# A serial recurrence after a pixel stage: half of the pixel stage moved into the first two sweeps

## The diff under test

The halves are now made of pairs: half 0 is pairs 0 and 1, half 1 is pairs 2 and 3. `head` handles pairs 0 and 1 only (16 pieces). The 16 pieces of pairs 2 and 3 are done inside the first two sweeps (TD, DT) of half 0, one piece per group of 16 lines: PE makes four bands after the first and the third line of the group, ACT applies GELU and multiplies by 0.5, POOL does the whole inverse Haar transform and the addition of x by additions and subtractions of whole arrays, and DVE takes the statistics, 512 elements after each of the first four lines of the next group. z lies in a kept array, `late`; its first half is scratch for this work, and it becomes `res` afterwards, so the residual loads of half 0 wait until the late work and its group norm (between DT and RL) are done. The PE and ACT loops of TD and DT of half 0 are unrolled. The diff, cut to its core:

```diff
+        band_affine = keep("band_affine", [P, 4, BANDS])
+        epst = keep("eps_kept", [P, 1])
+        late = whole.enter_context(nc.sbuf_tensor("late", [P, PAIRS * PIX2], F32, side="right"))
...
-            z = sb("z", [P, PAIRS, PIX2])
+            z = late[:, :].rearrange("p (n x) -> p n x", n=PAIRS)
...
-    PIECES = PAIRS * CHUNKS
+    NOW = PAIRS // 2
+    PIECES = NOW * CHUNKS
...
-                            sp.dma_start(x1s[dx, :, k * XLINES:(k + 1) * XLINES, bh, p - SRUN + 1:p + 1, :],
+                            sp.dma_start(x1s[dx, :, k * XLINES:(k + 1) * XLINES, 0, 2 * bh:2 * bh + 2, :],
...
+    GROUP = 16
+    PIECES = STEPS // GROUP + 1
+    XROW = CHUNK * 4
+    XLINES = XROW // W
...
+        xc = part(XROW)
+        x1 = part(XROW)
+        g = part(BANDS * CHUNK).rearrange("p (n x) -> p n x", n=BANDS)
+        both = part(CHUNK)
+        c2 = part(BANDS * P).rearrange("p (n m) -> p n m", n=BANDS)
+        mat = part(3 * P).rearrange("p (n m) -> p n m", n=3)
+        x1_stats = part(2 * PIECES * 4 * BNF).rearrange("p (n f) -> p n f", f=BNF)
...
-            dst = out[2 * p + s].rearrange("c (i a) w -> a c i w", a=2)
+            dst = out[4 * s + 2 * (p % 2) + p // 2].rearrange("c (i a) w -> a c i w", a=2)
...
+            def load_x(u):
+                p, k = PAIRS // 2 + u // PIECES, u % PIECES
+                sp.dma_start(xc, x[p * P:(p + 1) * P, k * XROW:(k + 1) * XROW]).then_inc(xc_in, 16)
+
+            def store_x1(u):
+                pp, k = u // PIECES, u % PIECES
+                tile = x1.rearrange("p (h a j) -> p a h j", h=XLINES, a=2)
+                for bh in range(2):
+                    for dx in range(2):
+                        sp.dma_start(x1s[dx, :, k * XLINES:(k + 1) * XLINES, 1, 2 * bh + pp, :],
+                                     tile[bh * C:(bh + 1) * C, dx]).then_inc(x1_stored, 16)
+
             for s in range(HALVES):
                 if s == 0:
-                    for r in range(INFLIGHT):
-                        load_rows(0, r, r, None)
-                    with sp.Fori(0, LOADS // INFLIGHT - 1) as k:
-                        for r in range(INFLIGHT):
-                            load_rows(0, k * INFLIGHT + (INFLIGHT + r), r, k * 16 + 16)
+                    for k in range(LOADS):
+                        load_rows(0, k, k % INFLIGHT, 16 * (k // INFLIGHT) if k >= INFLIGHT else None)
+                        if k == 0:
+                            sp.dma_start(c2, w_c2).then_inc(consts_in, 16)
+                            sp.dma_start(mat[:, 0, :], mats[:, M_GN, :]).then_inc(consts_in, 16)
+                            sp.dma_start(mat[:, 1:3, :], mats[:, M_SEL0:M_SEL1 + 1, :]).then_inc(consts_in, 16)
+                            load_x(0)
+                    for u in range(2 * PIECES):
+                        sp.wait_ge(x1_ready, u + 1)
+                        if u + 1 < 2 * PIECES:
+                            load_x(u + 1)
+                        store_x1(u)
+                    sp.wait_ge(x1_stored, 2 * PIECES * 4 * 16)
+                    sp.wait_ge(gn_done, 1)
...
+            def late_work(u, spot):
+                duo, n = spot // 3, spot % 3
+                if n == 2:
+                    act.wait_ge(g_ready, BANDS * u + 2 * (duo + 1))
+                    mine = g[:, 2 * duo:2 * duo + 2, :]
+                    nc.scalar.activation(mine, mine, ACT.Copy, scale=0.5).then_inc(g_halved, 1)
+                    return
+                band = 2 * duo + n
+                if n == 0:
+                    act.wait_ge(bands_ready, 2 * u + duo + 1)
+                    if duo == 0 and u > 0:
+                        act.wait_ge(g_free, u)
+                nc.scalar.activation(g[:, band, :], bank[4 + band][:, :], ACT.Gelu,
+                                     bias=band_affine[:, 3, band:band + 1],
+                                     scale=band_affine[:, 2, band:band + 1]).then_inc(g_ready, 1)
+
             for s in range(HALVES):
-
-                with act.Fori(0, LOADS // INFLIGHT) as k:
-                    for r in range(INFLIGHT):
-                        act.wait_ge(rows_in[r], k * 16 + 16 * (s * LOADS // INFLIGHT + 1))
-                        rows = y[:, bass.ds(k * (INFLIGHT * LOADROWS * LINE) + r * LOADROWS * LINE, LOADROWS * LINE)]\
-                            .rearrange("p (h b j) -> p b h j", b=HB, j=W2)
-                        for b in range(HB):
-                            last = nc.scalar.activation(rows[:, b], rows[:, b], ACT.Identity,
-                                                        bias=gn2_bias[:, s, b:b + 1],
-                                                        scale=gn2_scale[:, s, b:b + 1])
-                        last.then_inc(rows_ready, LOADROWS)
+                if s == 0:
+                    for k in range(3):
+                        normalise(0, k)
+                    for u in range(PIECES):
+                        for spot in range(BANDS + 2):
+                            late_work(u, spot)
+                        for k in range(3 + 2 * u, min(5 + 2 * u, LOADS)):
+                            normalise(0, k)
...
+                    for n in range(STEPS - 1):
+                        for c in range(CHAINS):
+                            turn(H2 - 1 - (n + 1) // 2, n % 2, n % 2, c, n + (base + 2))
+                            spot = (n % GROUP - 3) * CHAINS + c
+                            if 0 <= spot < BANDS + 2:
+                                late_work(PIECES + n // GROUP, spot)
...
+            def late_bands(u, duo):
+                pixels = z[:, u // PIECES, u % PIECES * CHUNK:(u % PIECES + 1) * CHUNK]
+                if duo == 0 and u > 0:
+                    pe.wait_ge(g_ready, u * BANDS)
+                for n in range(2):
+                    last = nc.tensor.matmul(bank[4 + 2 * duo + n][:, :], c2[:, 2 * duo + n, :], pixels,
+                                            start=True, stop=True)
+                last.then_inc(bands_ready, 1)
+
+            def with_bands(sweep, group):
+                base = sweep * STEPS + 1
+                for j in range(min(GROUP, STEPS - group * GROUP)):
+                    for c in range(CHAINS):
+                        step(sweep, c, j % 2, group * GROUP + (base + j))
+                        if c == 1 and j in (1, 3):
+                            late_bands(sweep * PIECES + group, j // 2)
+
             for s in range(HALVES):
                 for sweep in range(SWEEPS):
+                    if s == 0 and sweep in (TD, DT):
+                        if sweep == TD:
+                            pe.wait_ge(consts_in, 48)
+                        for group in range(PIECES):
+                            with_bands(sweep, group)
+                        continue
+                    if s == 0 and sweep == LR:
+                        pe.wait_ge(gn_mv, 1)
+                        nc.tensor.matmul(bank[4][:, 0:2], mat[:, 0, :], gn_st[:, 0, :], start=True, stop=True)\
+                            .then_inc(gn_mean, 1)
+                        pe.wait_ge(gn_var, 1)
+                        for bh in range(2):
+                            for n in range(2):
+                                last = nc.tensor.matmul(bank[5][:, 4 * n + 2 * bh:4 * n + 2 * bh + 2], mat[:, 1 + bh, :],
+                                                        gn_st[:, n, :], start=True, stop=True)
+                        last.then_inc(gn_sel, 1)
...
+            def late_stats(number, j):
+                if j == 0:
+                    dve.wait_ge(x1_ready, number + 1)
+                last = nc.vector.bn_stats(x1_stats[:, bass.ds(number * 4 + j, 1), :],
+                                          x1[:, j * CHUNK:(j + 1) * CHUNK])
+                if j == 3:
+                    last.then_inc(stats_ready, 1)
+
+            def td_group(group, last_group):
+                for j in range(GROUP - 2 if last_group else GROUP):
+                    if j % 2 == 0:
+                        dve.wait_ge(rows_ready, group * GROUP + (j + 3))
+                    for c in range(CHAINS):
+                        r = row(group * GROUP + (j + 1), c)
+                        step(TD, c, j % 2, r, r, group * GROUP + (j + 1))
+                    if j < 4 and not (isinstance(group, int) and group == 0):
+                        late_stats(group - 1 if isinstance(group, int) else group + -1, j)
+
+            def dt_group(group, last_group):
+                for j in range(GROUP - 1 if last_group else GROUP):
+                    for c in range(CHAINS):
+                        if j > 0 or not (isinstance(group, int) and group == 0):
+                            dve.wait_ge(turned[c], group * GROUP + j)
+                        step(DT, c, j % 2, row(group * -GROUP + (H - 2 - j), c), fresh[:, c, j % 2],
+                             group * GROUP + (STEPS + 1 + j))
+                    if j < 4:
+                        late_stats(group + (PIECES - 1), j)
...
+                    for j in range(4):
```

(166 more changed lines are left out.)

38 lines of the change are left out of this document (25 added, 13 removed).

## What the kernel has to compute

```
x = x + L0(gn(x))     # gn: group norm, 32 groups per image
x = x + L1(gn(x))
# the end of L0, after batch statistics over all images:
h = gelu(batchnorm(conv1x1(z, w_c2, b_c2)))        # 4 bands x 64 channels, 64x64 pixels
ll, lh, hl, hh = bands of h
y00 = (ll+lh+hl+hh)*.5; y01 = (ll+lh-hl-hh)*.5     # inverse Haar, to 128x128 pixels
y10 = (ll-lh+hl-hh)*.5; y11 = (ll-lh-hl+hh)*.5
# L1: four sweeps, down (td), up (dt), right (lr), left (rl); each 127 steps:
new = x_i + relu(conv1d(prev, K))                  # 64 -> 64 channels, 9 taps along the line
```

## Where the time went without the edit

| what | value |
|---|---|
| time, median of 3 runs | 3038.06 us (3036.28 to 3038.9) |
| time of the profiled execution | 3037.44 us |
| its span in the profile | 3035.6 us |
| busy: PE, DVE, ACT, POOL | 2701.7, 1829.2, 712.9, 436.0 us |
| PE matmuls of the sweeps, line 1096 | 2274.1 us busy |
| granted TensorE clock, mean | 0.945 |

### Profiler output for the unedited kernel

One profiled execution on the slowest core, in us unless ns is written; L12 is line 12 of the kernel. 1 busy time (PEld: TensorE's weight loads), 2 busy tenths in 40 slices (PEclk: granted clock), 3 DMA queues, 4 the chain that ended last, 5 costly groups with the idle time before them and its releaser, 6 DMA issues. The chain is left out here.

```text
span 3035.6 us, 60624 instructions
## 1 busy us (share of the span) xinstructions
PE 2701.7 (89%) x22094; PEld 2464.2 (81%) x22094; DVE 1829.2 (60%) x4928; ACT 712.9 (23%) x1585; POOL 436.0 (14%) x297
## 2 busy tenths in 40 slices
PE   4679855528999999999999997999999999999994
PEld 1235422208999999999999997999999999999994
DVE  7698499993444444466666665444444466666665
ACT  2498322216000555300000003300455500000000
POOL 0086377750000000000000500000000000000400
PEclk9789877758999999999999998999999999999997
DMA  8300177779500000000000836740000000000475
GB/s 342 133 1 1 50 214 213 211 195 256 80 0 0 0 0 0 0 0 0 0 0 0 160 61 191 186 65 0 0 0 0 0 0 0 0 0 0 96 125 111
DMA packets 513307, 204.26 MB, mean 67 GB/s; under 512 B 408048, under 2 KB 506608, under 8 KB 506992
## 3 DMA queue, kind: packets, MB, share of 16 engines
q1 hardware_dynamic: 428784, 182.78, 23.0%
q10 hardware_dynamic: 84480, 20.98, 3.2%
HBM read 136.59 MB, written 67.11 MB: 67 GB/s over the span
## 5 line engine op out<-in xcount | busy, mean ns | idle before, releaser
L1096 PE MATMUL bank<-line,taps 128*128 128x128 f32 x20320 | 2274.1, 274 | 33.7 <-DVE line L1131 32.0
L1096 PEld LDWEIGHTS bank<-line,taps 128*128 128x128 f32 x20320 | 2273.3, 191 | 34.4 <-DVE line L1131 32.3
L1119 DVE SCALAR_TENSOR_TENSOR line<-bank,y 128x128 f32<-128x128 f32 x2032 | 675.2, 332 | 1060.4 <-PE bank L1096 1057.2
L1121 DVE SCALAR_TENSOR_TENSOR y<-bank,y 128x128 f32 (+1 forms) x1520 | 565.8, 372 | 0.0
L1064 ACT ACTIVATE y<-fresh 64x128 f32 (+1 forms) x1024 | 325.4, 318 | 681.0 <-DVE fresh L1121 675.0
L966 POOL TENSOR_TENSOR y<-y,res 128x1024 f32<-128x1024 f32 x32 | 76.1, 2429 | 2146.4 <-DVE y L1121 2146.4
L780 PE MATMUL bank<-z,c 128*128 128x512 f32 x256 | 174.5, 848 | 113.3 <-ACT g L808 109.9
L780 PEld LDWEIGHTS bank<-z,c 128*128 128x128 f32 x256 | 67.5, 276 | 219.4 <-ACT g L808 151.2
L1053 ACT ACTIVATE y<-y,gn_bias,gn_scale x128 | 93.6, 802 | 640.3 <-DMA y<-x_rows 639.6
L1121 DVE SCALAR_TENSOR_TENSOR fresh<-bank,y 128x128 f32<-128x128 f32 x512 | 143.7, 281 | 0.0
L808 ACT ACTIVATE g<-bank,bn_affine 128x512 f32<-128x512 f32 x128 | 89.5, 776 | 208.0 <-POOL fly L825 207.7
(11 more groups left out here) (148 smaller groups left out, 880.2 us busy)
## 6 DMA issues: line engine op xcount, KB each, us to landing
xb<-in_x SPq DMA_DIRECT2D x16, 2048.0 KB, 16.3
xc<-in_x SPq DMA_DIRECT2D x32, 1024.0 KB, 5.9
x_rows<-x SPq DMA_DIRECT2D x64, 512.0 KB, 7.6
y<-x_rows SPq DMA_DIRECT2D x32, 1024.0 KB, 8.2
res<-x_rows SPq DMA_DIRECT2D x512, 64.0 KB, 2.7
out<-y ACTq DMA_DIRECT2D x160, 128.0 KB, 4.3
out<-y SPq DMA_DIRECT2D x96, 128.0 KB, 4.3
taps<-in_kern SPq DMA_DIRECT2D x1, 1280.0 KB, 5.5
```

The lines of the kernel that those rows point to most:

```text
L1096: last = nc.tensor.matmul(sums(c, sweep, parity), taps[:, sweep * SHIFTS + d, :], line[:, c, :, d:d + W2], start=(d == 0), stop=(d == SHIF ...
L1119: nc.vector.scalar_tensor_tensor(out=inner(line, c), in0=sums(c, sweep, parity), scalar=0.0, in1=src, op0=ALU.max, op1=ALU.add).then_inc(l ...
L1121: nc.vector.scalar_tensor_tensor(out=dst, in0=sums(c, sweep, parity), scalar=0.0, in1=src, op0=ALU.max, op1=ALU.add).then_inc(y_ready[c], 1)
```

## Timing with the edit

Faster: a run takes 3.1% less time than it did.

The changed kernel takes 2943.57 us (median of 4 runs, 2943.26 to 2943.79); the kernel before took 3037.99 us beside it (3036.28 to 3038.9). The ratio is 0.969, with a 95% interval of 0.9673 to 0.9707. The profiled span went from 3035.6 to 2942.0 us, 93.6 us less. The granted TensorE clock was 0.956 on average (0.945 before).

What follows compares the result with a forecast made beforehand. VectorE was taken to bound the pixel stage and TensorE the sweeps. From 3038 us, 162 and 2 us were removed and 57, 7 and 3 us added, giving 2941 us; the forecast was 2943 us, range 2927 to 2985.

Steps and rivals of the forecast that it cites:

- The removed time: Pixel stage: 16 pieces of about 10.1 us leave the path, 162 us, and about 2 us of aggregation.
- The added products: First two sweeps: TensorE's late band products add 3.6 us a piece, 57 us for 16 pieces.
- A wait of about 7 us between the second and third sweep: TensorE waits there for the last piece's statistics and the group norm, about 7 us.
- 3 us for late constants and small stalls: Added to the path beside products and group norm wait: some 3 us.
- All else hides: Sweeps: 0.68 us of statistics fits VectorE's idle time; GpSimd needs 15 us per group of 39 us.
- The way to the other side: Sweeps: GpSimd takes 30 us or more, holding VectorE about 10 us in 16 groups; about 3100 us; chance of slower 0.06.
- ScalarE falls behind by some 2 us and a second buffer covers it: Sweeps: GELUs at 0.776 us come on top of ScalarE's turns; the lag of some 2 us is covered.
- The sum: Whole kernel: 3038 - 162 - 2 + 57 + 7 + 3 = 2941 us; the stated forecast was 2943 us.

## Review

### Why the prediction was right

The forecast was 2943 us and the kernel took 2943.57 us. The main cause of the measured outcome: 16 of 32 pieces left a stage that VectorE bounds at about 10 us a piece (160.2 us less up to the end of that stage), and came back in two sweeps where of all their work only TensorE's products cost time (54.4 us more). With the regrouping of the halves alone, and all pieces in the pixel stage, the time stayed (3037.46 against 3038.02 us).

- *The removed time: 162 us of pieces and 2 us of aggregation.* Measured 160.2 us and 1.8 us (the aggregation went from 3.66 to 1.90 us). Right within 2 us.
- *The added products: 57 us.* Measured 54.4 us. The term was scaled from records of 128 columns at 0.112 us; records of 512 columns take 0.43 us, a little less than four times that, and 128 of them are 55.0 us. With the products cut to 64 columns, which frees 42.5 us of TensorE, the kernel got 40.1 us faster, although the GELUs, the 192 GpSimd operations and the statistics were all still there. So the products are the price in the sweeps, to within some 2 us.
- *A wait of about 7 us between the second and third sweep.* Measured 8.3 us on the way, and this step missed something: TensorE's clock falls to 0.50 while it waits and stays there for the first lines, which costs 2.2 us more. Without the late group norm and the last piece's statistics the kernel took 2932.73 us, 10.8 us less, and the clock stayed at 1.00; from the first product of the third sweep to VectorE's 33rd line update in it, it took 37.45 us instead of 39.60 us. The Trainium skill, "TensorE: Matmul & The Clock Gate", section "What's actually happening", puts an idle TensorE at 1.2 GHz; the trace agrees, with 0.50 in the windows from 1166 to 1172 us.
- *3 us for late constants and small stalls.* About 2.5 us lie at the hand-over to the sweeps: from the start of the aggregation to the first product it takes 20.34 us instead of 19.61 us, although the aggregation in it is 1.8 us shorter. The traces put it between the last operation of the group norm and VectorE's first one of the sweeps, which starts 5.67 us after it (521.35 to 527.02 us) instead of 2.86 us (683.34 to 686.20 us). Why that entry takes longer was not tested. A further 1 us lies behind the slow lines, up to the end of the span.
- *All else hides: VectorE has idle time for the statistics, GpSimd needs 15 us of 39 us.* Right. GpSimd's twelve operations take 1.26 to 1.30 us each, and a piece takes 17.4 us in the second sweep. It ends 14 us before VectorE wants it in the first sweep, 8.6 us in the second, and 5.1 us for the last piece, which VectorE wants right behind the sweep. Four operations more per piece cost 1.7 us in all where they would have cost 81 us on the path; twelve more cost 50.2 us, because VectorE then waits for the piece inside its line loop. Where the spare time is used up can be estimated: (8.6 + 2.0) / 1.27, some 8 operations more per piece in the second sweep, with 8.6 us of distance and 2.0 us for which GpSimd waits between the bands; (5.1 + 2.0) / 1.27, some 5 or 6, for the last piece. Nothing between four and twelve was measured.
- *The way to the other side: GpSimd needs 30 us a piece, VectorE is held about 10 us in each group, about 3100 us.* The mechanism is real, its price was put too high. With twelve operations more, GpSimd needed 30.8 us a piece, VectorE waited about 4 us in most groups of the first sweep and 5 us in those of the second, and the kernel took 2993.75 us, still less than the 3037.39 us of the kernel before. By the forecast's own figures, too, 15 + 30 us lie only 6 us behind a group of 39 us. So slow GpSimd operations of this size alone could not have turned the gain into a loss.
- *ScalarE falls behind by some 2 us and a second buffer covers it.* Right with the products as they are: ScalarE starts a turn up to 1.80 us after VectorE wrote the line, against 0.03 us outside the late work, and VectorE did not wait for a turn in the second sweep. With the products of 64 columns it did, for 2.5 us in all: the time that the products add to a group is part of what hides ScalarE.

The sum gave 2941 us. Its misses are small and partly cancel: 2 us too much removed, 2.6 us too much for the products, 3.5 us too little around the late group norm. That the total is off by 0.6 us is luck, and 2 us of the forecast were added to the sum without a term; that no term is off by more than 4 us is not luck.

### What to carry to other kernels

A serial recurrence can leave the engines beside its bounding one idle in a regular pattern. Work from a stage with another limit can then move there, and as long as it fits into that idle time, only its share on the recurrence's own bounding engine has to be paid. Whether it fits is a distance: for each other engine, from the end of its last operation to the first wait on it, estimated beforehand and then read from the first trace. Here, up to that distance the price was nothing (0.06 us over both sweeps with four more GpSimd operations a piece), and beyond it most of the excess (4.1 of 4.9 us a group in the second sweep with twelve more). Look at the last piece by itself, as its distance can be shorter (5.1 us against 8.6 us here). A wait for moved work at a stage boundary costs its length, and then TensorE's slow start, 2.2 us here.

### What was unexpected of the hardware

GpSimd and VectorE slow each other in the pixel stage and not in the sweeps. In the pixel stage after the change the last two pieces show it, the first with GpSimd at work (its last operation ends at 503.80 us), the second when it had finished (VectorE's timeline, the same columns as above):

```profile
498.58 4.10 DVE L889 SCALAR_TENSOR_TENSOR x<-fly,xc 128x512 f32<-128x512 f32 x3
...
502.60 1.75 DVE L893 SCALAR_TENSOR_TENSOR x<-corner,xc 128x512 f32<-128x512 f32 x1
504.27 1.88 DVE L897 SCALAR_TENSOR_TENSOR x<-fly,x 128x512 f32<-128x512 f32 x3
506.18 2.47 DVE L903 BATCH_NORM_STATS2 xs_stats<-x 128x6 f32<-128x512 f32 x4
508.57 1.88 DVE L889 SCALAR_TENSOR_TENSOR x<-fly,xc 128x512 f32<-128x512 f32 x3
510.37 0.69 DVE L893 SCALAR_TENSOR_TENSOR x<-corner,xc 128x512 f32<-128x512 f32 x1
```

The corner's operation takes 1.75 us beside GpSimd and 0.69 us alone, three operations of L889 take 4.10 and 1.88 us. Those of L897, which ran without GpSimd in both pieces, take 1.88 and 1.89 us. The whole piece takes 10.0 us and 6.8 us. GpSimd's own operations take up to 1.72 us there. In the sweeps they take 1.26 to 1.30 us and VectorE's line update 0.292 us, as without GpSimd (0.291 us), also with four more operations per piece (0.293 us). So by these two pieces some 3 of VectorE's 10 us a piece go with GpSimd's being at work, and in the sweeps neither engine shows such a loss. No run varied this alone. The Trainium skill, "SBUF — State Buffer", section "SBUF: two separate sides", says that a VectorE operation with two inputs in SBUF and a GpSimd operation that reads SBUF lock each other out of a shared port pair; the rows agree, as the pixel stage's operations read two SBUF tiles and the line updates read one of their inputs from PSUM.

A second point: a product record of 64 columns occupied TensorE for 0.098 us, hardly less than one of 128 columns (0.112 us), while one of 512 columns takes 0.43 us. So halving the columns from 128 made these float32 products hardly shorter here.
